# Fp16 passes for four groups of products in the last stage, with semaphore clears, constants and the store moved

**Trace summary.** One profiled execution on the slowest core, in us unless ns is written; L12 is line 12 of the kernel. 1 busy time (PEld: TensorE's weight loads), 2 busy tenths in 40 slices (PEclk: granted clock), 3 DMA queues, 4 the chain that ended last, 5 costly groups with the idle time before them and its releaser, 6 DMA issues. The chain is left out here.

```text
span 4607.5 us, 88670 instructions
## 1 busy us (share of the span) xinstructions
PE 4042.7 (88%) x34700; PEld 2257.5 (49%) x34700; DVE 3472.0 (75%) x4781; ACT 2982.6 (65%) x4498; POOL 2365.3 (51%) x1443
## 2 busy tenths in 40 slices
PE   5999999999998989985877777896888869999998
PEld 2666666666676644441111211344777443444443
DVE  5888888888884557756889898574777747888888
ACT  2777777777775459952677777782665726555564
POOL 2888888888884013320221110461666526666665
PEclk7999999999999989985899999897999979999999
DMA  2122212221120011100120100340000333333342
GB/s 81 45 51 57 57 42 51 57 57 48 48 48 1 1 70 46 69 1 28 62 73 31 43 22 13 109 138 26 13 14 13 102 92 94 95 100 99 95 105 75
DMA packets 139405, 261.47 MB, mean 57 GB/s; under 512 B 23908, under 2 KB 71908, under 8 KB 137388
## 3 DMA queue, kind: packets, MB, share of 16 engines
q1 hardware_dynamic: 123572, 215.01, 17.2%
q0 software_dynamic: 15424, 40.89, 2.6%
HBM read 170.31 MB, written 49.76 MB: 48 GB/s over the span
## 5 line engine op out<-in xcount | busy, mean ns | idle before, releaser
L513 POOL TENSOR_TENSOR a_prob_low<-a_prob_whole,a_prob_high 128x1024 f16<-128x1024 f32 x512 | 1084.9, 2130 | 276.6 <-ACT a_prob_high L403 276.6
L487 DVE TENSOR_REDUCE a_part_max<-a_top 128x2 f32<-128x1024 f32 x512 | 626.1, 1223 | 218.6 <-PE a_top L314 212.6
L400 ACT ACTIVATE a_prob_whole<-a_score 128x1024 f32<-128x1024 f32 x512 | 525.3, 1026 | 332.4 <-PE a_score L303 320.4
L757 ACT ACTIVATE a_prob<-a_score 128x512 f32<-128x512 f32 x1024 | 533.0, 603 | 260.7 <-PE a_score L701 260.7
L789 DVE TENSOR_REDUCE a_part_max<-a_side 128x2 f32<-128x1024 f32 x512 | 595.1, 1219 | 86.3 <-PE a_side L672 86.3
L1920 POOL TENSOR_TENSOR m_scaled<-m_acted,m_gate 128x512 f32<-128x512 f32 x264 | 433.2, 1649 | 271.5 <-DVE m_acted L2038 201.6
L403 ACT ACTIVATE a_prob_high<-a_score 128x1024 f16<-128x1024 f32 x512 | 521.9, 1019 | 0.0
L302 PE MATMUL a_score<-a_qa,a_ka 128*128 128x256 f16 x2048 | 476.2, 273 | 0.0
L303 PE MATMUL a_score<-a_qb,a_kb 128*128 128x256 f16 x2048 | 476.1, 273 | 0.0
L369 PE MATMUL a_o_ps<-a_v,a_prob_high 128*128 128x65 f16 x4096 | 428.1, 193 | 6.3 <-POOL a_prob_low L513 3.4
L371 PE MATMUL a_o_ps<-a_v,a_prob_high 128*128 128x64 f16 x4096 | 426.9, 194 | 0.0
(11 more groups left out here) (440 smaller groups left out, 10378.0 us busy)
## 6 DMA issues: line engine op xcount, KB each, us to landing
m_gate<-gates SPq DMA_DIRECT2D x264, 256.0 KB, 5.1
a_ka<-a_nat_high_k SPq DMA_DIRECT2D x128, 128.0 KB, 2.4
e_gate<-gates SPq DMA_DIRECT2D x8, 2048.0 KB, 7.0
slots<-in_slots SPq DMA_DIRECT2D x19, 520.0 KB, 4.1
a_qa<-a_nat_high_q SPq DMA_DIRECT2D x64, 128.0 KB, 2.4
a_qa<-a_nat_low_q SPq DMA_DIRECT2D x64, 128.0 KB, 2.4
a_qb<-a_nat_high_q SPq DMA_DIRECT2D x64, 128.0 KB, 2.4
a_kb<-a_nat_low_k SPq DMA_DIRECT2D x64, 128.0 KB, 2.4
```

The lines of the kernel that those rows point to most:

```text
L400: eng.activation(prob_whole[:, e % RING, :, :, :], score[:, e % 2, :, :, :], ACT.Exp, scale=scale)
L487: eng.tensor_reduce(part_max[:, i, c, :, qt % 4], top[:, :, :], AX.X, ALU.max).then_inc(max_done, 1)
L513: eng.tensor_tensor(prob_low[:, e % RING, :, :, :], prob_whole[:, e % RING, :, :, :], prob_high[:, e % RING, :, :, :], ALU.subtract).then_ ...
L757: eng.activation(prob[:, e % RING, h, :], score[:, step % SLOTS, :], ACT.Exp).then_inc(exp_done, 1)
```

**Old kernel.**

| what | before |
| --- | --- |
| time, median of 3 runs (lowest to highest) | 4643.16 us (4641.54 to 4646.2) |
| time of the profiled execution, and its span | 4609.9 us, 4607.5 us |
| mean granted clock of TensorE | 0.947 |
| busy share: TensorE, VectorE, ScalarE, GpSimd | 88%, 75%, 65%, 51% |
| last stage, first matmul to last addition | 3759.66 to 4598.24 us |
| last transfer of x issued; last kept constant issued | 4.94 us; 14.64 us |

**Task.**

```python
shifted = jnp.pad(x, ((0, 0), (1, 0), (0, 0)))[:, :T]
delta = shifted - x
low = jnp.tanh((x + delta * mu_x) @ W_x1).reshape(B, T, 5, PROJ_LR)
mus = jnp.einsum('blnr,dnr->blnd', low, W_x2) + x_bias
xr, xw, xk, xv, xg = [x + delta * mus[:, :, i] for i in range(5)]
r = xr @ W_r
w = jnp.tanh(xw @ W_w1) @ W_w2 + b_w2
k = xk @ W_k
v = xv @ W_v
g = xg @ W_g
w = -jnp.exp(w)
# scan over t, for each head:  o_t = r_t S + r_t u k_t v_t;  S = exp(w_t) S + k_t v_t
# o is normalised for each head, scaled and shifted, times silu(g), then @ W_o
...
# feed-forward: sigmoid scores, the 8 best of 64 experts and a shared one,
# each down(silu(gate(x)) * up(x)), all experts computed, weighted by a gate
```

**Change tried.** The semaphores of a stage are cleared by SyncE inside the next stage's block, so that the separate clearing block goes; a stage's semaphores are held until then. The kept constants are loaded by SyncE inside the block of the first layer norm. The output is stored in eight parts, each when its chunk is complete. The tokens in the routed experts' buffers are laid out so that a partition reads four rows that are contiguous in memory. In the last stage the products with W_r, W_k, W_v and W_w2 are done as three fp16 passes: the four constants are split once, and four operands are split in every chunk, the high halves by ScalarE and the low halves by VectorE. Left out of the diff below are the calls of `clear_before` in the other stages.

```diff
@@ -22,9 +22,10 @@
 
 class Place:
 
+    before = None
 
     def __init__(self, nc, ctx, stage):
-        self.nc, self.ctx, self.stage, self.sems = nc, ctx, stage, []
+        self.nc, self.ctx, self.stage, self.sems, self.held = nc, ctx, stage, [], ExitStack()
 
     def sb(self, name, shape, dt=F32):
         return self.ctx.enter_context(self.nc.sbuf_tensor(f"{self.stage}_{name}", shape, dt))
@@ -33,16 +34,17 @@
         return self.ctx.enter_context(self.nc.psum_tensor(f"{self.stage}_{name}", shape, dt))
 
     def sem(self, name):
-        self.sems.append(self.ctx.enter_context(self.nc.semaphore(f"{self.stage}_{name}")))
+        self.sems.append(self.held.enter_context(self.nc.semaphore(f"{self.stage}_{name}")))
         return self.sems[-1]
 
+    def clear_before(self, eng):
+        for s in Place.before.sems if Place.before else ():
+            eng.sem_clear(s)
+
     def close(self):
-
-        with self.nc.Block() as block:
-            @block.sync
-            def _(eng):
-                for s in self.sems:
-                    eng.sem_clear(s)
+        if Place.before:
+            Place.before.held.close()
+        Place.before = self
 
 
 class Steps:
@@ -59,7 +61,7 @@
         eng.wait_ge(self.sem, rnd * len(self.names) + self.place[name])
 
 
-def layer_norm(nc, stage, res_t, xn_t, avg, ident, bias, arrived=()):
+def layer_norm(nc, stage, res_t, xn_t, avg, ident, bias, arrived=(), loads=(), loads_in=None):
 
 
 
@@ -91,6 +93,12 @@
             return slice(c * BANK, (c + 1) * BANK)
 
         with nc.Block() as block:
+            @block.sync
+            def _(eng):
+                pl.clear_before(eng)
+                for to, source in loads:
+                    eng.dma_start(to, source).then_inc(loads_in, 16)
+
             @block.tensor
             def _(eng):
                 for c in range(CH + LAG):
...
@@ -1515,11 +1531,11 @@
              "mean": 30, "var": 33, "out": 63}
     ACT_AT = {"low": 1, "low5": 2, "wt": 6, "ew0": 10, "ew1": 10, "decay0": 10, "decay1": 10, "vs0": 11,
               "ew2": 13, "ew3": 13, "decay2": 13, "decay3": 13, "vs1": 16, "vs2": 20, "vs3": 24,
-              "gs": 28, "o": 29, "sq": 32, "std": 36}
+              "hw": 6, "h3": 7, "h2": 8, "h0": 10, "gs": 28, "o": 29, "sq": 32, "std": 36}
     DVE_AT = {"z": -1, "mixed1": 3, "mixed3": 4, "mixed2": 5, "mixed0": 7, "mixed4": 8,
               "kv0": 14, "carry0": 14, "scan0": 14, "u0": 15, "rs0": 15, "kv1": 17, "carry1": 17, "scan1": 17, "u1": 18, "rs1": 18,
               "kv2": 21, "carry2": 21, "scan2": 21, "u2": 22, "rs2": 22, "kv3": 25, "carry3": 25, "scan3": 25, "u3": 26, "rs3": 26,
-              "cen": 31, "eps": 34, "rstd": 43, "norm": 45, "affine": 45, "gated": 47, "res": 64}
+              "cen": 31, "eps": 34, "rstd": 43, "norm": 45, "affine": 45, "gated": 47, "res": 64, "lw": 7, "l3": 8, "l2": 9, "l0": 11}
     POOL_AT = {"delta": -2, "x1": 3, "x3": 4, "x2": 5, "x0": 7, "x4": 8}
     LAST = {"std": 35, "rstd": 36, "norm": 36, "affine": 36, "gated": 36, "out": 38, "res": 39}
 
@@ -1545,7 +1561,10 @@
         pl = Place(nc, ctx, stage)
         shape = {"cols": [P, 20], "w_x1": [P, 2, P], "w_x2": [P, 5, P], "w_w1": [P, P], "w_w2": [P, GROUPS, P], "w_r": [P, GROUPS, P], "w_k": [P, GROUPS, P], "w_v": [P, GROUPS, P],
                  "w_g": [P, P], "w_o": [P, P], "pick": [P, GROUPS, P], "blocks": [P, P]}
-        const = {n: pl.sb(n, s) for n, s in shape.items()}
+        const = {n: pl.sb(n, s) for n, s in shape.items() if n not in ("w_r", "w_k", "w_v", "w_w2")}
+        SPLIT = {"r": 0, "k": 1, "v": 2, "w": 3}
+        OF_MIXED = {"0": 0, "2": 1, "3": 2}
+        LAST_USE = ["r3", "k3", "v3", "w3"]
         MU, XB, DB, U, GW, GB = 0, 1, 6, 10, 14, 15
         cols = const["cols"]
         zero = pl.sb("zero", [P, 1])
@@ -1560,8 +1579,13 @@
         w = pl.sb("w", [P, 3 * J, P])
         w_high = pl.sb("w_high", [P, 2, 3 * J, P], F16)
         w_low = pl.sb("w_low", [P, 2, 3 * J, P], F16)
+        c_high = pl.sb("c_high", [P, 4, GROUPS, P], F16)
+        c_low = pl.sb("c_low", [P, 4, GROUPS, P], F16)
+        m_high = pl.sb("m_high", [P, 4, BANK], F16)
+        m_low = pl.sb("m_low", [P, 4, BANK], F16)
         with ExitStack() as early:
             route = Place(nc, early, stage)
+            const.update({n: route.sb(n, shape[n]) for n in ("w_r", "w_k", "w_v", "w_w2")})
             score = route.sb("score", [P, NT, SMALL_EXPERTS])
             rest = route.sb("rest", [P, 2, GROUP_TILES, SMALL_EXPERTS])
             gates = route.sb("gates", [P, 2, GROUP_TILES, EX])
...
@@ -1674,6 +1701,12 @@
                             for e in range(2):
                                 row = gates_d[2 * J * n + 2 * j + e:2 * J * n + 2 * j + e + 1, pair * PAIR:(pair + 1) * PAIR]
                                 eng.dma_start(gate[e * 64:e * 64 + 64, g % 2, j, :], row.broadcast_to([64, PAIR])).then_inc(gate_in[g % 2], 16)
+                for c in range(CH):
+                    at = slice(c * BANK, (c + 1) * BANK)
+                    eng.wait_ge(summed, (UNITS - 1) * CH + c + 1)
+                    eng.wait_ge(dve_done, dve_no["res", c])
+                    eng.dma_start(out_d[:, at], res_t[:, at]).then_inc(out_in, 16)
+                eng.wait_ge(out_in, 16 * CH)
 
             @block.tensor
             def _(eng):
@@ -1763,18 +1796,14 @@
                     elif name == "out":
                         after_dve(eng, "gated", c)
                         mm = eng.matmul(dst, const["w_o"][:, :], cen[:, :], start=True, stop=True)
-                    elif name[0] == "w":
-                        after_act(eng, "wt", c)
-                        mm = eng.matmul(dst, const["w_w2"][:, j, :], wt[:, :], start=True, stop=True)
-                    elif name[0] == "v":
-                        after_pool(eng, "x3", c)
-                        mm = eng.matmul(dst, const["w_v"][:, j, :], mixed[:, 3, :], start=True, stop=True)
-                    elif name[0] == "k":
-                        after_pool(eng, "x2", c)
-                        mm = eng.matmul(dst, const["w_k"][:, j, :], mixed[:, 2, :], start=True, stop=True)
                     else:
-                        after_pool(eng, "x0", c)
-                        mm = eng.matmul(dst, const["w_r"][:, j, :], mixed[:, 0, :], start=True, stop=True)
+                        i = SPLIT[name[0]]
+                        after_dve(eng, {"r": "l0", "k": "l2", "v": "l3", "w": "lw"}[name[0]], c)
+                        if c == 0 and j == 0:
+                            eng.wait_ge(c_split, 4)
+                        eng.matmul(dst, c_high[:, i, j, :], m_high[:, i, :], start=True, stop=False)
+                        eng.matmul(dst, c_high[:, i, j, :], m_low[:, i, :], start=False, stop=False)
+                        mm = eng.matmul(dst, c_low[:, i, j, :], m_high[:, i, :], start=False, stop=True)
                     mm.then_inc(pe_done, 1)
 
                 logits()
@@ -1810,8 +1839,17 @@
                         op = eng.activation(low5[:, :], work[:, bank_of[name, c], :], ACT.Tanh)
                     elif name == "wt":
                         after_pe(eng, "tanh_w", c)
-                        after_pe(eng, "w3", c - 1)
+                        after_dve(eng, "lw", c - 1)
                         op = eng.activation(wt[:, :], work[:, bank_of["tanh_w", c], :], ACT.Tanh)
+                    elif name[0] == "h":
+                        i = OF_MIXED.get(name[1], 3)
+                        after_pe(eng, LAST_USE[i], c - 1)
+                        if i == 3:
+                            after_act(eng, "wt", c)
+                            op = eng.activation(m_high[:, i, :], wt[:, :], ACT.Copy)
+                        else:
+                            after_pool(eng, f"x{j}", c)
+                            op = eng.activation(m_high[:, i, :], mixed[:, j, :], ACT.Copy)
                     elif name == "gs":
                         after_pe(eng, "g", c)
                         after_dve(eng, "gated", c - 1)
@@ -1846,7 +1884,11 @@
                                    logit[:, g, :], ACT.Sigmoid).then_inc(scored, 1)
                 eng.wait_ge(const_in, 16 * len(shape))
                 for slot in range(SLOTS):
+                    if slot == 5:
+                        for i, n in enumerate(("w_r", "w_k", "w_v", "w_w2")):
+                            eng.activation(c_high[:, i, :, :], const[n][:, :, :], ACT.Copy).then_inc(c_high_done, 1)
                     if slot == 10:
+                        eng.wait_ge(c_split, 4)
                         for pair in range(CH // 2):
                             eng.wait_ge(stored[pair], 16)
                     for name, c in act_jobs[slot]:
@@ -1969,9 +2011,17 @@
                                                       op0=ALU.mult, op1=ALU.add)
                     elif name[0:5] == "mixed":
                         after_pe(eng, f"mu{j}", c)
```

(53 more changed lines are left out.)

**After the run.** About level: a run takes 0.35% less time than it did.

Over 20 runs each the kernel after takes 4623.62 us (median) and the kernel before 4641.26 us. The ratio is 0.9965 with a 95% interval of 0.9956 to 0.9974, so about 16 us (12 to 20; 17.6 by the medians) are gained, less than half of the 37 us forecast. (One run of the kernel after, of 6149 us at a mean granted clock of 0.61 where the others had 0.94 to 0.95, is not part of the ratio.)

A forecast was written before the change was run, and what follows sets the result against it. The prediction took TensorE and VectorE as both nearly full in the last stage, the rest of the gain lying on the serial path. Terms 5 + 9 + 4 + 14 + 5 = 37 us gave 4606 us, 8 in 10 between 4580 and 4634.

The forecast's parts named there:

- 5 us gained in the last stage: Last stage: fp16 passes free 27 us of TensorE, much of it turning into waiting; 5 us booked, one-time constant split included.
- The price of a split: Last stage, VectorE: 0.93 us for the nearest row, so four splits add up to 3.7 us a chunk.
- The start: Kernel start: first matmul at 15.23 us is released by the opening block; moving the constants behind it brings about 9 us.
- The stage ends: Fourteen other stage ends, about 190 semaphores: dropping separate clears would give 18 us at the last stage's price; 14 booked.
- The end: Kernel end: without the clears before the store's issue (2.6 us), and with seven eighths stored early, about 4 us gained.
- The row layout: Two routed expert stages: longer DMA rows give perhaps 5 us.
- The slower side named in the forecast: Last stage: splits put VectorE's 3.7 us on each chunk's path twice, 60 us against 32 gained: 4671 us; slower 0.05.

**Why the forecast was wrong.**

**Main cause.** The measured outcome is a gain of 32 to 40 us at the stage ends, the start and the end of the kernel, less some 20 us that the last stage lost, because VectorE's four extra splits in every chunk lie on its path. With the splits' low halves left out and all fp16 passes kept, the last stage took 837.7 us; with the splits made for nobody and fp32 products, 854.1 us; with both, as changed, 856.5 us; with neither, 836.4 us. Of the 20 us some 7 were lost in this profile while TensorE's granted clock was at its lower level; that it fell again and again was seen only in kernels with both the splits and the passes.

**The step that failed: 5 us gained in the last stage.** The forecast took TensorE to be relieved by 27 us and booked 5 of them as gained, and it put the four splits a chunk on VectorE at no time of their own on the path. It had the prices right, as 0.86 us for an fp32 product and 0.64 for three passes were measured, and it had right that most of the saving turns into waiting: the passes shortened the experts' steps by 2 us without low halves and by 4 us beside the splits. What it had wrong is that VectorE, not TensorE, paces the slots, so that the splits are paid. The busy shares of before, 95% and 88%, hid that: TensorE's waits were short and spread, and of the 29.3 us of them between 3870 and 4480 us, 25.2 ended with an instruction of VectorE. Nor had the forecast a term for the clock, which it took at 0.99. So the term is about -20 us in place of +5 (15 to 20 us in the profiles, 18 to 24 in the timed runs of the kernels with and without it), and this is the miss.

How the splits reach the path can be seen in one chunk. (A chunk of the mixing is 34 slots; a slot is read from one start of VectorE's gated product to the next; the splits sit in slots 7, 8, 9 and 11, and seven of the eight chunks have these slots among the experts' steps.) VectorE's timeline of the kernel with fp32 products and no splits, around the reciprocal of the norm of the chunk before (start us, length us):

```profile
4099.20 1.73 DVE L2067 TENSOR_TENSOR m_lows<-m_scaled,m_high 128x512 f16<-128x512 f32 x1
4100.85 3.34 DVE L2033 RECIPROCAL m_std<-m_std 128x512 f32<-128x512 f32 x1
4104.11 0.62 DVE L1964 TENSOR_TENSOR all_res_t<-all_res_t,m_out 128x512 f32<-128x512 f32 x1
```

TensorE's timeline of that kernel at the product that waits for this addition:

```profile
4104.80 0.39 PE L1721 MATMUL m_out<-m_high,m_w_high 128*128 128x512 f16 x1 [0.67 <-DVE all_res_t L1964]
```

The same place in the kernel after, VectorE:

```profile
4108.80 1.09 DVE L2024 TENSOR_TENSOR m_m_low<-m_mixed,m_m_high 128x512 f16<-128x512 f32 x1
4109.81 0.67 DVE L2088 TENSOR_TENSOR m_acted<-m_acted,m_up_down 128x512 f32<-128x512 f32 x1
4110.41 1.16 DVE L2094 TENSOR_TENSOR m_lows<-m_scaled,m_high 128x512 f16<-128x512 f32 x1
4111.49 3.34 DVE L2060 RECIPROCAL m_std<-m_std 128x512 f32<-128x512 f32 x1
4114.76 0.62 DVE L2024 TENSOR_TENSOR m_m_low<-m_mixed,m_m_high 128x512 f16<-128x512 f32 x1
4115.30 0.67 DVE L1983 TENSOR_TENSOR all_res_t<-all_res_t,m_out 128x512 f32<-128x512 f32 x1
```

and TensorE:

```profile
4113.08 0.38 PE L1806 MATMUL m_work<-m_m_high,m_c_low 128*128 128x512 f16 x1
4116.02 0.61 PE L1731 MATMUL m_out<-m_high,m_w_high 128*128 128x512 f16 x1 [2.57 <-DVE all_res_t L1983]
4116.43 0.63 PE L1732 MATMUL m_out<-m_lows,m_w_high 128*128 128x512 f16 x1
4116.85 0.63 PE L1733 MATMUL m_out<-m_high,m_w_low 128*128 128x512 f16 x1
```

VectorE runs without a gap, its splits before and behind the reciprocal, and the addition that frees the output bank comes after both. TensorE stands still for 2.57 us where it stood 0.67 us with fp32 products and no splits; with fp32 products and splits that nobody reads it stood 1.98 us there. The windows view of slots 7 to 13 and then of slot 14 to the end of the same period of that chunk shows the rest. First the kernel with fp32 products and no splits:

```profile
4093.72:4116.30 22.58, 21.11 (x82) 8.97 (x80) 20.49 (x23) 17.30 (x27) 14.71 (x10) 1.00 0.50 127
4116.30:4194.73 78.43, 75.07 (x294) 32.41 (x293) 68.28 (x90) 41.71 (x71) 52.09 (x33) 1.00 0.39 100
```

and the kernel after:

```profile
4103.57:4128.94 25.37, 21.57 (x90) 8.80 (x89) 22.86 (x27) 18.59 (x29) 15.50 (x10) 0.93 0.43 122
4128.94:4206.85 77.91, 72.95 (x301) 31.28 (x300) 68.39 (x90) 42.88 (x73) 52.24 (x33) 1.00 0.40 98
```

In the second window TensorE is busy 2.1 us less, and the window is only 0.5 us shorter: the rest of its saving is waiting. In the first VectorE has 2.4 us more to do and the window is 2.8 us longer, but the granted clock is 0.93 there. Two kernels with the same last stage for these engines show what each is worth. Slots 7 to 13 of that chunk in the kernel before with the passes and splits alone:

```profile
4134.92:4158.78 23.86, 20.23 (x90) 8.28 (x89) 22.77 (x27) 18.57 (x29) 15.52 (x10) 1.00 0.42 115
```

and in the kernel after with the old row layout:

```profile
4100.46:4127.15 26.69, 22.88 (x90) 9.15 (x89) 22.85 (x27) 18.59 (x29) 15.50 (x10) 0.87 0.49 127
```

At the full clock the same work takes 23.86 us, 1.3 more than with fp32 products and no splits; at 0.93 it takes 25.37 and at 0.87 26.69. So a fall of 3.4 us costs 1.5 us here and one of 6.8 costs 2.8, and VectorE's own work is the same in all three. Summed over the stretch 3870 to 4480 us, the waits of TensorE by who ended them, in the kernel with fp32 products and no splits (us, times, longest):

```profile
PE m_out L1721 <- DVE all_res_t L1964: 9.2, 9, 3.3
PE m_up_down L1721 <- DVE m_acted L2061: 6.2, 14, 0.6
```

and in the kernel after:

```profile
PE m_up_down L1731 <- DVE m_acted L2088: 20.0, 31, 2.0
PE m_out L1731 <- DVE all_res_t L1983: 16.0, 14, 2.8
```

In these two rows VectorE ends 36.0 us of TensorE's waits where it ended 15.4. With the passes and no low halves the same two rows hold 29.1 us, with splits that nobody reads and fp32 products 23.5: the passes' saving and the splits both turn up there as waits.

The account closes. Each row is of one profiled execution: the last stage up to its first gated product, its steps (first to last gated product), and the falls of TensorE's granted clock to its lower level between 3870 and 4560 us:

```
                                 before the steps   steps   falls (us in all)
fp32 products, no splits               49.8         778.7   none
fp16 passes, no low halves             52.9         776.9   1 (6.8)
fp32 products, splits not read         54.6         792.3   1 (6.8)
before with passes and splits          55.8         787.9   2 (6.8)
after                                  54.2         794.5   6 (20.5)
after with the old row layout          55.6         797.3   5 (23.9)
```

In the kernel after the part before the steps is 4.4 us longer than with fp32 products and no splits, and the steps 15.8; together, but for rounding, that is the 20.1 us between the stages. In the steps the splits cost 13.6 us (792.3 against 778.7), the passes give 4.4 back (787.9), and four more falls of the clock cost 6.6 (794.5).

**The price of a split** was put at 0.93 us, four of them at up to 3.7 us a chunk. In the chunk above they take 1.10, 1.09, 0.62 and 0.69 us, in all 3.5 us. That step held. With fp32 products such splits made a chunk 2.0 us longer (102.6 us against 100.6), so somewhat over half of their time was not made good elsewhere.

The three passes come 0.215 us apart, as forecast. The Trainium skill, "TensorE: Matmul & The Clock Gate", section "Wait — 56ns, not 53.3ns?", gives 215.7 ns between the starts of 512-column matmuls at the full clock, and this trace agrees.

**The start**, 9 us forecast from the constants behind the opening block: the first arithmetic instruction starts 9.6 to 9.8 us sooner. Right. (The first norm itself took 34.7 us in the profile of after and 31.0 to 32.6 us in four other kernels with that start, against 32.4 and 32.7 before.)

**The stage ends**, 14 us forecast: the fourteen gaps fell from 28.6 to 13.0 us, by 15.6. Right. (The forecast took its price from some 27 clears in the last stage; the source has 30 semaphores there.)

**The end**, 4 us forecast: from the last addition to the end of the span it takes 2.4 us in place of 9.3. The mechanism was right, and the 6.9 us are more than was booked: 2.6 of them lie ahead of the store's issue, and the rest, behind it, is with a last store of one eighth; no run changed the store alone.

**The row layout**, 5 us forecast: with the old layout put back the kernel took 0.9959 of before, with the new one 0.9965, intervals of 0.0013 and 0.0009 to each side. Nothing was gained that these runs can show.

Start, stage ends and end sum to 32 us, and without the fp16 part all the rest measured 40 us (33 to 47), where 32 were forecast for it. So the miss is in one term. That the others came out in sum is in part luck: the stage ends and the end gave nearly 5 us more than booked, and the layout's 5 us did not come.

**The slower side named in the forecast** put the splits on the path twice over, 60 us. The direction was right; they are on it less than once (13.6 us in the steps, of 3.5 us in each of seven chunks).

**What to carry to other kernels.**

Two engines at 95% and 88% say little about which one sets the pace: look at who ends the short waits of the busier one, and at the slots where the other works without a gap. Work moved from TensorE to VectorE is to be priced where it lands in VectorE's order; beside a 3.3 us reciprocal a split of 0.6 us delays an addition for which TensorE stands still. Before two nearly equal stage times are put down to the same cause, the granted clock in both is to be read: here 854.1 and 856.5 us hid a gain of 4.4 and a loss of 6.6. Where an edit has several parts, one kernel without the doubtful part tells more than the sum: this one is 0.87% faster than before without its fp16 part and 0.35% with it.

**What the runs showed of the hardware.**

A split of 128x512 from fp32 to fp16 on VectorE takes 0.62 to 0.69 us where GpSimd does nothing at the time, and 1.09 to 1.10 us where a GpSimd product or addition runs all through it; this held for all 28 splits of chunks 1 to 7 but one, which GpSimd overlapped for about 0.3 us and which took 0.81 us. In this part of the kernel after, GpSimd's timeline shows such a pair of operations behind the splits at 4105.44 and 4108.80 us:

```profile
4104.38 1.60 POOL L1962 TENSOR_TENSOR m_scaled<-m_acted,m_gate 128x512 f32<-128x512 f32 x1 [0.20 <-issue]
4105.94 1.72 POOL L1943 TENSOR_TENSOR m_mixed<-m_mixed,all_xn_t 128x512 f32<-128x512 f32 x1
4107.62 1.72 POOL L1962 TENSOR_TENSOR m_scaled<-m_acted,m_gate 128x512 f32<-128x512 f32 x1
4109.30 1.72 POOL L1943 TENSOR_TENSOR m_mixed<-m_mixed,all_xn_t 128x512 f32<-128x512 f32 x1
```

The Trainium skill, "GPSIMD Engine Reference", section "8. Key points", says that GpSimd shares its interfaces to SBUF with VectorE and collides with VectorE instructions that have two SBUF inputs. These splits have two, and the trace agrees.

TensorE's clock fell again and again in the last stage only where splits and passes were both there. In the chunk above, after the wait of 2.57 us, matmuls start 0.43 us apart in place of 0.215 (the lower of the two levels, 1.2 GHz) for 3 us. Between 3870 and 4560 us the granted clock of the kernel after falls six times, each for 3.4 us, that of the one with the old layout five times for 3.4 or 6.8 us, and that of the one with fp16 passes and splits alone twice; all the others, before included, fall once or never. In these three kernels it falls within 1.2 us of the end of a wait of 2.0 to 2.8 us. Four of the chunks have a fall in the kernel after and none in the one with passes and splits alone, and slots 7 to 13 are 1.5 to 1.7 us longer in them, the length being in slots 12 and 13; from the first gated product to the last, 14 us more at the lower level go with 6.6 us more time. The same wait does not always bring the fall. The same place of the kernel before with passes and splits alone:

```profile
4147.37 0.39 PE L1708 MATMUL m_out<-m_high,m_w_high 128*128 128x512 f16 x1 [2.57 <-DVE all_res_t L1960]
4147.60 0.38 PE L1709 MATMUL m_out<-m_lows,m_w_high 128*128 128x512 f16 x1
4147.81 0.38 PE L1710 MATMUL m_out<-m_high,m_w_low 128*128 128x512 f16 x1
```

The wait before it is 2.57 us as well, and the matmuls behind it are 0.215 us apart. Why the clock falls in one chunk and not in another stays open.

The first expert stage took 215.4 us in one execution and 239 to 246 us in seven others, among them one of the same kernel. A stage that differs by 25 us between two single profiles is no evidence of a change until a third one is seen.
